# Fixed lead for the K/V ring loads, and bf16 copies of the query and output weights written by GpSimd

## What was changed

The ring loads are no longer issued as soon as their K/V rows are stored and their slot is free, but not before 81920 matmul columns of the list ahead of their first use. The own-token store and the stores of new bf16 copies of Wq and Wo are issued by GpSimd. Stages 1 to 3 of the queries and the second pass over Wo load these copies through SyncE. In stage 0 the query weights have four buffers instead of two; two of them lie in the ring's last slot, whose first load then waits for the last query job of stage 0.

```diff
+RING_AHEAD = 81920
 def ring_trigger():
     ...
     for n, (s, g, j) in enumerate(RING):
         x = SEQ_END[("K", 4 * j + 3, 3)]
         if n >= NSLOT:
             x = max(x, SEQ_AV[ring_last_pair(n - NSLOT)])
+        need = seq_s[first_use[n]]
+        while SEQ_COLS[x + 1] < SEQ_COLS[need] - RING_AHEAD:
+            x += 1
         at.setdefault(x, []).append(n)
...
+    wq0 = [wqb[0], wqb[1], at("wq0_2", R3 + 4096 * (NSLOT - 1), [128, 2048], BF16),
+           at("wq0_3", R3 + 4096 * NSLOT + 4128 * (NSLOT - 1), [128, 2048], BF16)]
...
         def sync_program(e):
...
+                    if m1 == JOB_MM[kind] and kind == "Q" and 16 <= 16 * a + b + 2 < 64:
+                        n = 16 * a + b + 2
...
+                        job_done(e, job)
+                        e.dma_start(out=wqb[n % 2][:], in_=wq_scr[:, n % 16]
+                                    ).then_inc(s_wqb_ld[n % 2], 16)
+                    if m1 == JOB_MM[kind] and kind == "WO" and (b == 3 or (b == 2 and a >= 14)):
+                        k = a + (20 if b == 3 else 4)
+                        if k < 32:
+                            job_done(e, job)
+                            load_wo(k)
...
-                        elif kind == "KN" and a % 4 == 3:
-                            s = a // 4
-                            roped(e, "K", a, 3)
-                            e.wait_ge(s_own, a + 1)
-                            e.dma_start(out=xo_pv[:, :, s * 512:(s + 1) * 512],
-                                        in_=xoT[:, :, :]).then_inc(s_xost, 16)
...
+                    if n == NSLOT - 1:
+                        job_done(e, ("Q", 0, 15))
+                        e.wait_ge(s_wqst[2], 64)
+                        e.wait_ge(s_wqst[3], 64)
...
         def gpsimd_program(e):
...
+                if it[0] == "J" and it[2] == 0:
+                    kind, a, b = it[1]
+                    if kind == "Q" and a == 0:
+                        e.wait_ge(s_wq_ld[b % 4], 16 * (b // 4 + 1))
+                        e.dma_start(out=wq_scr[:, b], in_=wq0[b % 4][:]).then_inc(s_wqst[b % 4], 16)
+                    elif kind == "WO" and b == 0:
+                        e.wait_ge(s_wo_ld[a % 2], 16 * (a // 2 + 1))
+                        e.dma_start(out=wo_scr[:, a], in_=wob[a % 2][:]).then_inc(s_wost[a % 2], 16)
...
+                    elif kind == "KN" and a % 4 == 3:
+                        s = a // 4
+                        e.wait_ge(s_own, a + 1)
+                        e.dma_start(out=xo_pv[:, :, s * 512:(s + 1) * 512],
+                                    in_=xoT[:, :, :]).then_inc(s_xost, 16)
...
                     elif kind == "Q":
                         q = 16 * a + b
-                        if q + 2 < 64:
+                        if q + 4 < 16:
                             job_done(e, it[1])
-                            e.dma_start(out=wqb[q % 2][:], in_=wq[:, (q + 2) % 16]
-                                        ).then_inc(s_wq_ld[q % 2], 16)
+                            e.wait_ge(s_wqst[q % 4], 16 * (q // 4 + 1))
+                            e.dma_start(out=wq0[q % 4][:], in_=wq[:, q + 4]
+                                        ).then_inc(s_wq_ld[q % 4], 16)
```

More of the change, by code:

```diff
@@ L226, in wow_buf @@
     b = (k - 14) % 4
-    return b, (k - 16) // 4 + (8 if b < 2 else 0)
+    return b, (k - 16) // 4
 def ring_last_pair(n):
@@ L235, in ring_last_pair, with seq_columns @@
     return PAIR_NO[(16 * s + 4 * g + 3, 8 * j + 7)]
+def seq_columns():
+    total, at = 0, []
+    for it in SEQ:
+        at.append(total)
+        if it[0] == "S":
+            total += 1024
+        elif it[0] == "AV":
+            total += 1032
+        elif it[0] == "J":
+            total += (it[3] - it[2]) * (512 if JOB_MM[it[1][0]] == 16 else 128)
+    return at
+SEQ_COLS = seq_columns()
+RING_AHEAD = 81920
 def ring_trigger():
     at = {}
+    first_use = {RING_NO[(s, h // 4, p // 8)]: i for i, (u, p) in reversed(list(enumerate(PAIRS)))
+                 for s, h in [UNITS[u]]}
+    seq_s = {it[1]: x for x, it in enumerate(SEQ) if it[0] == "S"}
     for n, (s, g, j) in enumerate(RING):
@@ L244, in ring_trigger @@
             x = max(x, SEQ_AV[ring_last_pair(n - NSLOT)])
+        need = seq_s[first_use[n]]
+        while SEQ_COLS[x + 1] < SEQ_COLS[need] - RING_AHEAD:
+            x += 1
         at.setdefault(x, []).append(n)
+    assert all(x > SEQ_END[("Q", 0, 15)] for x, ns in at.items() if NSLOT - 1 in ns)
     return at
@@ L274, in build_program @@
     acc_scr = nc.dram_tensor("acc_scr", [16, 128, OWN], F32, kind="Internal").ap()
+    wq_scr = nc.dram_tensor("wq_scr", [128, 16, 2048], BF16, kind="Internal").ap()
+    wo_scr = nc.dram_tensor("wo_scr", [128, 16, 2048], BF16, kind="Internal").ap()
     xo_pv = xo_scr.rearrange("a p c -> p a c")
@@ L395, in build_program @@
         s_qtab = sem("qtab_ld")
-        s_wq_ld = [sem(f"wq_ld{i}") for i in range(2)]
+        s_wq_ld = [sem(f"wq_ld{i}") for i in range(4)]
+        s_wqb_ld = [sem(f"wq_bf_ld{i}") for i in range(2)]
+        s_wob_ld = [sem(f"wo_bf_ld{i}") for i in range(4)]
+        s_wqst = [sem(f"wq_st{i}") for i in range(4)]
+        s_wost = [sem(f"wo_st{i}") for i in range(2)]
         s_ring = [sem(f"ring_ld{i}") for i in range(NSLOT)]
@@ L425, in build_program @@
         s_feat = [sem(f"feat_ld{i}") for i in range(3)]
-        s_wo_ld = [sem(f"wo_ld{i}") for i in range(4)]
+        s_wo_ld = [sem(f"wo_ld{i}") for i in range(2)]
         s_xt = [sem(f"xt_ld{i}") for i in range(3)]
@@ L502, in sync_program, with load_wo @@
         def sync_program(e):
+            def load_wo(k):
+                b, o = wow_buf(k)[0], k % 16
+                if k < 18:
+                    e.wait_ge(s_wost[o % 2], 16 * (o // 2 + 1))
+                else:
+                    e.wait_ge(s_wost[0], 128)
+                    e.wait_ge(s_wost[1], 128)
+                e.dma_start(out=wob[b][:], in_=wo_scr[:, o]).then_inc(s_wob_ld[b], 16)
             def store_out(m, tc):
@@ L558, in sync_program @@
                                         ).then_inc(s_xt[v % 3], 16)
+                    if m1 == JOB_MM[kind] and kind == "Q" and 16 <= 16 * a + b + 2 < 64:
+                        n = 16 * a + b + 2
+                        if n < 18:
+                            for i in range(4):
+                                e.wait_ge(s_wqst[i], 64)
+                        job_done(e, job)
[6 more added lines that the diff above has]
+                            load_wo(k)
                     if m1 == JOB_MM[kind]:
@@ L569, in sync_program @@
                                 store_v(e, a, b)
-                        elif kind == "KN" and a % 4 == 3:
-                            s = a // 4
-                            roped(e, "K", a, 3)
-                            e.wait_ge(s_own, a + 1)
-                            e.dma_start(out=xo_pv[:, :, s * 512:(s + 1) * 512],
-                                        in_=xoT[:, :, :]).then_inc(s_xost, 16)
[L576 to L582, removed]
+                        elif kind == "Q" and a == 3 and b in (2, 5):
+                            i = b // 3
+                            job_evicted(e, ("KN", 15, 0))
+                            e.wait_ge(s_own, 16)
+                            e.wait_ge(s_fst[0], 128 * (i + 1))
+                            e.wait_ge(s_fst[1], 128 * (i + 1))
+                            e.dma_start(out=feat[i][:, :, :], in_=ft_pv[:, :, i * 512:(i + 1) * 512]
+                                        ).then_inc(s_feat[i], 16)
                         elif kind == "Q" and b == 15:
@@ L608, in sync_program @@
                 if it == ("AV", EARLY):
-                    e.wait_ge(s_s, EARLY + 1)
+                    e.wait_ge(s_av, EARLY + 1)
+                    load_wo(16)
+                    load_wo(17)
                     e.dma_start(out=wg8[0][:], in_=wg_d[:, 0]).then_inc(s_g_ld[0], 16)
@@ L698, in gpsimd_program @@
                         store_v(e, a, b)
+                    elif kind == "V" and a == 1 and b == 1:
+                        e.wait_ge(s_xn, 5)
+                        e.dma_start(out=wq0[2][:], in_=wq[:, 2]).then_inc(s_wq_ld[2], 16)
+                        e.dma_start(out=wq0[3][:], in_=wq[:, 3]).then_inc(s_wq_ld[3], 16)
+                    elif kind == "KN" and a % 4 == 3:
[3 more added lines that the diff above has]
+                                    in_=xoT[:, :, :]).then_inc(s_xost, 16)
                     elif kind == "K" and b == 3:
@@ L731, in gpsimd_program @@
                                         scalar2=None, op0=ALU.mult).then_inc(s_cc, 1)
[L732 to L743, removed]
+                    elif kind == "WO" and b == 2 and a + 2 < 16:
+                        job_done(e, it[1])
+                        e.wait_ge(s_wost[a % 2], 16 * (a // 2 + 1))
+                        load_wo(a + 2)
         def vector_program(e):
@@ L1195, in tensor_program @@
                             q = 16 * a + b
```

(12 more changed lines are left out.)

## The program it belongs to

```python
xn = layernorm(x)                                   # x: 2 x 8192 x 2048, float32
q, k, v = rope(xn @ Wq + bq), rope(xn @ Wk + bk), xn @ Wv + bv   # 16 query heads, 4 K/V heads of 128
attn = softmax(causal(q @ k.T / sqrt(128))) @ v @ Wo + bo
ffn = (silu(xn @ Wg.T) * (xn @ Wu.T)) @ Wd.T        # uint8 weights, 5632 hidden
out = x + attn + ffn
```

## The kernel as it stood

| | before |
|---|---|
| measured, median of 3 | 4105.04 us (4099.95 to 4167.69) |
| profiled execution | 4100.12 us, span 4098.3 us on the slowest core |
| TensorE busy (matmul) | 3858.4 us, 94% |
| VectorE / ScalarE / GpSimd busy | 1427.8 / 1486.5 / 383.9 us |
| 200 to 400 us: TensorE busy, granted clock | 142.58 of 200 us, 0.87 |
| 2600 to 4098 us: TensorE busy, granted clock | 1486.80 of 1498 us, 1.00 |
| own-token store, 2048 KB | 4 issues, median 21.0 us to landing |
| query weight load, 512 KB as bf16 | 64 issues, median 5.9 us to landing |

### Profiler output for the unedited kernel

One profiled execution on the slowest core, in us unless ns is written; L12 is line 12 of the kernel. 1 busy time (PEld: TensorE's weight loads), 2 busy tenths in 40 slices (PEclk: granted clock), 3 DMA queues, 4 the chain that ended last, 5 costly groups with the idle time before them and its releaser, 6 DMA issues.

```text
span 4098.3 us, 67091 instructions; the slowest of 8 cores (4074.1 to 4098.3 us)
## 1 busy us (share of the span) xinstructions
PE 3858.4 (94%) x25236; PEld 2050.8 (50%) x25236; DVE 1427.8 (35%) x1999; ACT 1486.5 (36%) x1786; POOL 383.9 (9%) x906
## 2 busy tenths in 40 slices
PE   4867889999999999999999999999999999999998
PEld 2424445555566666666664444444444444444443
DVE  5855765665444333210111222222222222222221
ACT  3213335666777778888883001011000111100000
POOL 0002222222211111110111000000000000000000
PEclk9989999999999999999999999999999999999999
DMA  7564354334432144424425311111234111111222
GB/s 219 152 165 83 116 147 92 111 114 127 78 105 93 43 115 96 132 63 114 114 64 126 93 37 42 37 41 41 75 104 131 42 37 39 39 37 46 87 91 81
DMA packets 172586, 365.50 MB, mean 89 GB/s; under 512 B 45424, under 2 KB 74352, under 8 KB 163056
## 3 DMA queue, kind: packets, MB, share of 16 engines
q1 hardware_dynamic: 158256, 310.34, 25.4%
q0 software_dynamic: 14016, 50.87, 7.7%
HBM read 346.40 MB, written 65.08 MB: 100 GB/s over the span
## 4 chain that ended last, share of the span: by engine, by line
PE 82%; DVE 8%; DMA 5%; issue 3%; ACT 1%; POOL 0%; DVEq 0%; SPq 0%; ACTq 0%; POOLq 0%
PE P L1115 15%; PE P L1272 15%; PE P L1123 15%; PE P L1166 11%; PE P L1146 10%; PE P L1249 4%; PE P L1240 4%; PE P L1222 3%; PE P L1227 3%; DMA wqb<-wq_t 2%; DVE stats L770 1%; DMA xt<-x_ownT 1%; DVE rb L825 1%; DVE t L827 1%; PE P L1216 1%
## 5 line engine op out<-in xcount | busy, mean ns | idle before, releaser
L1047 ACT ACTIVATE ptb<-P,ccol 128x1024 bf16<-128x1024 f32 (+7 forms) x1280 | 1215.8, 963 | 547.1 <-PE P L1146 469.0
L1166 PE MATMUL P<-vring,ptb 128*128 128x129 bf16 x8704 | 712.6, 222 | 32.1 <-DVE attb L862 18.4
L1166 PEld LDWEIGHTS P<-vring,ptb 128*128 128x128 bf16 x8704 | 593.1, 98 | 274.1 <-issue 58.7
L1146 PE MATMUL P<-qt,kring 128*128 128x512 bf16 (+7 forms) x2560 | 672.1, 345 | 1.3 <-ACT ptb L1047 0.4
L1095 ACT ACTIVATE fgo<-P,cst_s 128x512 f32<-128x512 f32 x176 | 120.9, 687 | 1459.3 <-PE P L1115 1459.3
L1115 PE MATMUL P<-xnf,wgb 128*128 128x512 bf16 x2816 | 622.2, 379 | 1.1 <-DVE ost L966 1.0
L1123 PE MATMUL P<-xnf,wub 128*128 128x512 bf16 x2816 | 622.2, 379 | 0.0
L1272 PE MATMUL P<-gu,wdb 128*128 128x512 bf16 x2816 | 608.1, 379 | 0.0
L1115 PEld LDWEIGHTS P<-xnf,wgb 128*128 128x128 bf16 x2816 | 275.2, 98 | 333.7 <-issue 1.7
L1272 PEld LDWEIGHTS P<-gu,wdb 128*128 128x128 bf16 x2816 | 275.2, 98 | 332.6
L1123 PEld LDWEIGHTS P<-xnf,wub 128*128 128x128 bf16 x2816 | 275.1, 98 | 332.7
(11 more groups left out here) (75 smaller groups left out, 1890.9 us busy)
## 6 DMA issues: line engine op xcount, KB each, us to landing
xb<-x_perm SPq DMA_DIRECT2D x60, 1024.0 KB, 6.5
wqb<-wq_t POOLq DMA_DIRECT2D x64, 512.0 KB, 5.9
wg<-wg SPq DMA_DIRECT2D x88, 256.0 KB, 2.6
wu<-wu SPq DMA_DIRECT2D x88, 256.0 KB, 3.0
wd<-wd SPq DMA_DIRECT2D x32, 704.0 KB, 6.3
vring<-v_scr SPq DMA_DIRECT2D x40, 516.0 KB, 7.2
kring<-kt_scr SPq DMA_DIRECT2D x40, 512.0 KB, 6.1
wob<-wo_t POOLq DMA_DIRECT2D x32, 512.0 KB, 8.0
```

What stands on the lines that cost most here:

```text
L1047: e.activation(out=ptb[i % 4][:, :, c0:512], in_=SB[i % 2][:, :, c0:512], func=AF.Exp, scale=EXPS, bias=ccol[:, h:h + 1]).then_inc(s_p, 1)
L1146: mm = e.matmul(out=SB[i % 2][:, t, c0:512], lhsT=kring[n % NSLOT][:, kt * 128:(kt + 1) * 128], rhs=qt[:, h * 512 + c0:(h + 1) * 512], sta ...
L1166: mm = e.matmul(out=AVQ[:, qi, 0:129], lhsT=ptb[i % 4][:, t, qi * 128:(qi + 1) * 128], rhs=vring[n % NSLOT][:, kt, :], start=(p == 0 and t ...
```

## Forecast, written ahead of the run

TensorE, busy for 94% of the span, was taken to bound the kernel. 20 + 4 + 9 + 4 + 3 - 8 = 32 us off about 4101 us gave 4069 us, range 4045 to 4092 us.

## On the chip

Change in run time: -0.63%.

The changed kernel takes 0.9937 of the time before (95% interval 0.9909 to 0.9966), some 26 us less: 4075.35 and 4073.54 us against 4099.95 and 4105.04 us. The median of all its four executions, 4297.72 us, says nothing of the change, because in the two that took 4520.09 and 4605.99 us the cores of one die ran at a granted clock of 0.86 to 0.88 where the other die had 0.98 to 0.99. The profiled execution took 4075.35 us.

A forecast was written before the change was run, and what follows sets the result against it.

The forecast's parts named there:

- The step that failed: Whole span: TensorE, 94% busy, hardly waits after 1600 us, so only earlier idle time and a little later can be won.
- the output projection: Output projection: 10.3 us of TensorE waits behind evictions shrink a little with half the weight traffic, 3 us won.
- GpSimd's new waits: Stage 0: GpSimd must see each store land and also multiplies masks; VectorE catches part of the rest; 8 us taken off.
- The ring loads and the own-token store in one queue: Start of stage 0: five ring loads and the 2 MB store delay V stores; parting them wins about 20 of 24 us.
- 20 + 4 us: Start of stage 0: 20 us from waits behind V stores, 4 us from matmuls at a higher clock in two windows.
- The way to a slower kernel: Stage 0: GpSimd, held by stores, delivers masks late, SyncE its loads; 60 us lost against 40 won, 4121 us; 3%.
- The query weights: Query weight waits of 21.4 us: 9 us won in stage 0 by four buffers, 4 us later by half the bytes.

## Review

### Why the prediction came near the total and was wrong on where it comes from

The forecast was 32 us less, at 4069 us; the change brought some 26 us, at about 4074 us. That the sum came out near is luck: its terms missed in both directions and cancelled.

**The step that failed.** The prediction held that TensorE hardly waits after 1600 us, so that the change could win back only idle time of the first 1600 us and a little at the output projection. Summed from stretches that are medians over the cores, the first 1660 us (up to the last query matmul) became 3.7 us longer, and all of the gain lay behind them: 15.4 us in the second pass of the output projection and 8.2 us after the last eviction. The two terms that were mis-sized most are GpSimd's new waits, put at 8 us and worth 23, and the output projection, put at 3 us and worth 15. The 8.2 us at the end stood in no term.

**Main cause.** The gain is the second pass of the output projection and the end of the program: 15.4 and 8.2 us, together 23.6 us, more than the 20.7 us by which the median core's span fell. With the bf16 copy of the output weights alone added to the old kernel, the stretch from the first feed-forward matmul to the last matmul of the projection fell from 85.4 to 70.0 us, as in the full change, and the time to 0.9949. With only GpSimd's two waits for the last output stores taken out, the stretch from the last eviction to the end fell from 11.4 to 3.2 us on every core, and the time to 0.9970.

**The ring loads and the own-token store in one queue: right mechanism, little gain.** Five ring loads and the 2 MB store stood ahead of the small V stores on SyncE's queue, and the prediction counted 20 + 4 us for parting them, from a 19.5 us wait behind a V store and 4.2 us at the next eviction, at a clock of 0.61 to 0.79. It took the DMA engines for full in both windows that it read; in the second they were at 0.65. The 19.5 us went, and the stretch from the first query matmul to the first score fell by 18.3 us; the 4.2 us stayed, in the changed kernel too, so they never belonged to it. But with these two parts of the change alone (the ring loads' lead and the moved store) the time fell only to 0.9981: of the 18.3 us, 7.7 were left when stage 0's queries were done and 4.1 at the last query matmul. A wait removed at one place was taken as time removed at the end. The first queries came 3.9 us later there, and the wait for query weights rose from 16.2 to 24.9 us (median of the cores), about 4 us of it in stage 0; what else took the gain back was not traced.

**Moving the store also delayed the queries, which the prediction had not listed.** GpSimd reached the store 51 us earlier than SyncE had. The store then ran together with the rope-table load for the last round of keys before the queries, which took 12.2 us where the two such loads of the kernel before took 4.9 and 6.2. The first query matmul came at 235.2 us and not at 226.2. With the store back on SyncE and all else kept, it came at 228.1 us, but stage 0's queries were done at 369.8 us, hardly before the 370.5 us of the changed kernel: GpSimd's waits had taken over.

**GpSimd's waits: right cost, wrong size.** The prediction took off 8 us because GpSimd must see each new bf16 copy of the query weights land before it goes on to the masks. TensorE's wait for masks rose from 12.4 to 33.7 us, and stage 0's queries took 90.1 us in place of 75.2. With the reload moved one job later, so that it waits for a store issued one job earlier, the mask wait was 13.2 us, the stretch 66.7 us, and the kernel 0.9889 of before. So GpSimd's waits cost some 23 us, and they are where the expected gain of stage 0 went: with the later reload, stage 0's queries are done 347.6 us after the start, 17 us earlier than in the kernel before (364.9 us), though the store still goes out early. The size came out too small because one landing was taken as a small addition. GpSimd's program waits in order, so load, landing of the store, next store and mask make one series: the stores in the chain that ended last start 7 to 10 us apart (at 254.68, 263.29 and 273.50 us, and so on). The way to a slower kernel that the prediction named, late masks all through stage 0, was real, at about a third of its 60 us.

**The query weights: right in size.** The prediction counted 9 us for stage 0, from four buffers, and 4 us later, from half the bytes. On the slowest core the wait fell from 21.4 to 8.5 us; in the median of the cores it fell from 9.3 us to nothing in stage 0 and from 7.2 to 3.1 us later. It did not shorten stage 0, because the held masks took its place; only with the reload one job later does it show.

**The output projection: mis-sized by five.** It was counted as 3 us, because its waits summed to 10.3 us and half the weight traffic should "shrink" them "a little". All of them went, and the clock dips with them: in the window from 2220 to 2240 us TensorE did 13.69 us of matmul at a granted clock of 0.87 before, and 20.00 us at 1.00 after. The same window showed the DMA engines at full share (1.03) before, and a lighter load took the waits away altogether: with the copy of the output weights alone, the tokens that the eviction adds arrived in 6.6 us and not in 12.1, and no matmul of the projection waited for an eviction. Whether it is the fewer bytes or the other queue that matters was not taken apart by a run. The numbers speak for the bytes. The profile counts a casting load by the bf16 that it writes; that it reads twice as much shows in the bytes read from HBM, 346.40 MB before and 312.85 MB after, 33.55 MB less, when 64 of the 96 weight loads came from bf16 copies. By bytes read, the casting loads took 66.3% of the engines' time for 8.66 MB there and the plain transfers 34.5% for 4.19 MB, about the same for each MB. The Trainium skill ("DMA: Bandwidth & Descriptors", SWDGE vs HWDGE vs iDMA) says that a cast on the way is possible only in DMAs that GpSimd issues. This trace agrees as far as it goes: before, the query and output weights, cast from float32 on the way, came on the software queue, and after, the copies, already bf16, come on the hardware one.

**The end.** The change also deletes GpSimd's last two waits, `e.wait_ge(s_out[0], 512)` and the same for `s_out[1]`, which the excerpt of the diff ahead does not show. The prediction, which looked only at where work is done, had no term for them. Taking them out is worth 8.2 us, a third of the result. What the 8.2 us consist of stays open. The last store lands within 2.1 us of its issue, no engine is busy after it, and the trace has no packet on the instruction queues in that time. The Trainium skill ("Runtime: NRT & Kernel Launch", Instruction fetch mechanics) says that a jump outside the loaded pages makes an engine wait for code; no run here shows that.

### What to carry to other kernels

Read a change in stretches between fixed pieces of work, not in sums of waits: here 18 us that were truly removed at one point were outweighed by 9 us lost ahead of it and 15 us lost behind it, and only the stretches showed that the gain lay 2000 us later. When a transfer moves to another engine, ask when that engine will reach it and what it does next: GpSimd was earlier with the store than SyncE, and then late with its masks. If a buffer is refilled after a store, let the wait be for a store issued one step earlier; here that alone was worth some 20 us.

### What the runs showed of the hardware that was not expected

- In the second pass of the output projection (2220 to 2260 us of the kernel before) the casting loads on the software queue took 66.3% of the DMA engines' time for 4.33 MB, the plain transfers on the hardware queue 34.5% for 4.19 MB. By the bytes that the profile counts, which for a casting load are the bf16 bytes written, a casting load kept the engines nearly twice as long; by the float32 bytes read, 8.66 MB, about as long.
- Two waits of GpSimd at the end, on semaphores for which SyncE waits too, lengthened the span by 8.2 us, with all work done: 11.4 us from the last eviction with them, 3.2 us without, the same on eight cores. A kernel with the waits still in but other instructions ahead of them had 7.3 us, so the cost is not fixed.
